# Three reorderings in a fused state-space and feed-forward kernel: low parts before a convolution pair, a state product one slot later, one silu before another

**Trace summary.** The page is one execution under the profiler, slowest core; times in us unless marked ns, Lnnn a source line. Parts: engine busy times, 40 slices in busy tenths (PEclk is TensorE's granted clock), DMA queues, the critical chain, the costliest instruction groups (busy, mean ns, idle before and its releaser), DMA issues. The chain is left out here.

```text
span 357.7 us, 5983 instructions; the slowest of 8 cores (351.3 to 357.7 us)
## 1 busy us (share of the span) xinstructions
PE 327.5 (92%) x2148; PEld 255.0 (71%) x2148; DVE 247.7 (69%) x447; ACT 188.6 (53%) x354; POOL 123.3 (34%) x175
## 2 busy tenths in 40 slices
PE   0788889899999999999999988999998989999994
PEld 0787567686777867777888865554456889999992
DVE  2889968999879977699599536885336364444424
ACT  2486176339643387435652387644154566666631
POOL 3594335104231122312320603421123185555531
PEclk9999899999999999999899999999899999999998
DMA  7997011000500057000530007140873475554101
GB/s 178 289 320 240 24 18 15 0 0 2 177 2 0 0 143 211 0 3 0 67 53 0 21 12 243 37 150 2 238 234 147 153 251 186 176 178 118 60 30 59
DMA packets 21157, 36.11 MB, mean 101 GB/s; under 512 B 4488, under 2 KB 6280, under 8 KB 20616
## 3 DMA queue, kind: packets, MB, share of 16 engines
q1 hardware_dynamic: 19016, 34.42, 31.1%
q0 software_dynamic: 2112, 1.31, 2.9%
HBM read 32.12 MB, written 4.92 MB: 104 GB/s over the span
## 5 line engine op out<-in xcount | busy, mean ns | idle before, releaser
L1092 PE MATMUL first_sum<-xt_hi,w_hi 128*128 128x512 f32 (+2 forms) x116 | 43.6, 376 | 0.5 <-DVE dt_work L855 0.5
L829 DVE SCALAR_TENSOR_TENSOR even_blocks<-raw,scan_vectors,even_blocks 128x256 f32<-128x256 f32 (+1 forms) x84 | 42.4, 570 | 1.7 <-ACT even_blocks L635 1.6
L1092 PE MATMUL first_half<-xt_hi,w_hi 128*128 128x512 f32 (+3 forms) x92 | 37.8, 411 | 5.9 <-DVE xt_lo L814 3.3
L1093 PE MATMUL first_sum<-xt_lo,w_hi 128*128 128x512 f32 (+2 forms) x116 | 39.4, 340 | 0.0
L1094 PE MATMUL first_sum<-xt_hi,w_lo 128*128 128x512 f32 (+2 forms) x116 | 39.4, 340 | 0.0
L829 DVE SCALAR_TENSOR_TENSOR odd_blocks<-raw,scan_vectors,odd_blocks 128x512 f32<-128x512 f32 x54 | 37.6, 760 | 0.1
L499 POOL COPY raw<-halo 128x3 f32<-128x3 f32 x45 | 16.8, 378 | 58.4 <-DVE even_blocks L829 37.3
L1093 PE MATMUL first_half<-xt_lo,w_hi 128*128 128x512 f32 (+3 forms) x92 | 34.3, 372 | 0.0
L1094 PE MATMUL first_half<-xt_hi,w_lo 128*128 128x512 f32 (+3 forms) x92 | 34.2, 371 | 0.0
L505 POOL COPY halo<-raw 128x3 f32<-128x3 f32 x36 | 13.2, 368 | 58.2 <-ACT odd_blocks L635 35.1
L634 ACT ACTIVATE raw<-first_sum 128x512 f32<-128x512 f32 (+1 forms) x28 | 14.0, 499 | 36.4 <-PE first_sum L1094 35.1
(11 more groups left out here) (262 smaller groups left out, 875.9 us busy)
## 6 DMA issues: line engine op xcount, KB each, us to landing
gu_w_raw<-in_w_gate SPq DMA_DIRECT2D x16, 256.0 KB, 4.0
gu_w_raw<-in_w_up SPq DMA_DIRECT2D x16, 256.0 KB, 4.8
dn_w_raw<-rotated_dram SPq DMA_DIRECT2D x16, 256.0 KB, 2.7
u_tiles<-in_u SPq DMA_DIRECT2D x3, 1024.0 KB, 9.8
odd_blocks<-in_w_in SPq DMA_DIRECT2D x10, 256.0 KB, 10.4
odd_blocks<-in_w_out SPq DMA_DIRECT2D x2, 1024.0 KB, 7.8
u_tiles<-in_u SPq DMA_DIRECT2D x2, 512.0 KB, 5.5
z<-in_w_down SPq DMA_DIRECT2D x1, 1024.0 KB, 13.2
```

The costliest lines, as they stand in the source:

```text
L829: ins = nc.vector.scalar_tensor_tensor(acc, raw_at(b, ci)[:, k:k + size], cw[:, t, k:k + 1], acc, ALU.mult, ALU.add)
L1092: nc.tensor.matmul(dst, w_hi[:, n, k, 0:m], hi[:, k], start=(k == 0), stop=False)
L1093: nc.tensor.matmul(dst, w_hi[:, n, k, 0:m], lo[:, k], start=False, stop=False)
```

**Timings so far.**

| | before |
|---|---|
| median of 3 runs | 359.43 us (359.42 to 361.33) |
| the profiled execution's own time | 359.48 us |
| span of the slowest core, and of the fastest | 357.7 us, 351.3 us |
| TensorE busy | 327.5 us (92%) |
| VectorE busy | 247.7 us (69%) |
| ScalarE busy | 188.6 us (53%) |
| GpSimd busy | 123.3 us (34%) |

**Reference program.**

```
xn = layernorm(x)
z, xBC, dt_raw = split(xn @ in_proj_w.T)          # z: 1024, xBC: 1024 + 2*128, dt: 64 heads
xBC = silu(depthwise_conv4(xBC) + conv_b)         # causal, 4 taps
dt = softplus(dt_raw + dt_bias);  A = -exp(A_log)
state = decay * state + B.T @ (weight * x)        # over the tokens, per head
y = C @ state + D * x                             # and the part inside a chunk
x = x + rmsnorm(y * silu(z)) * norm_weight @ out_proj_w.T
x = x + ffn(layernorm(x))
```

**Patch.** Three orders are changed and nothing is added or left out. On VectorE all four low parts of block one's tokens (the second block, index 1, in the code) run before block zero's first convolution pair; before, the pair ran between the first and the second of them. On TensorE the state product of block zero's second tile of 128 tokens comes behind projection 8 of block one and not behind projection 7. On ScalarE the two silus over block four's convolved tiles come before the copy of gate tile 6 and the silu over gate tiles 0 to 5.

```diff
--- before.py
+++ after.py
@@ -754,11 +754,11 @@
                     nc.scalar.activation(em[j % 2][:, r, :], d_ps[n % 2], ACT.Exp).then_inc(dec_exp, 1)
 
 
+            silu(b, C_C, SPLIT + 2)
+            silu(b, SPLIT + 3, NR - 1)
+            copy_z(Z_AMONG)
             act.wait_ge(z_copied, Z_AMONG)
             nc.scalar.activation(z[:, 0:Z_AMONG, :], z[:, 0:Z_AMONG, :], ACT.Silu).then_inc(z_gated, 1)
-            copy_z(Z_AMONG)
-            silu(b, C_C, SPLIT + 2)
-            silu(b, SPLIT + 3, NR - 1)
             for t in range(Z_AMONG + 1, Z_FRONT):
                 copy_z(t)
             act.wait_ge(added, NBK)
@@ -916,12 +916,9 @@
             apply(1, range(2, SUB[1]))
             start_dt(0)
             finish_dt(0)
-            low_part(1, 0)
-            conv(0, 0)
-            low_part(1, 1)
-            low_part(1, 2)
-            low_part(1, 3)
-            for pair in range(1, 5):
+            for k in range(KD):
+                low_part(1, k)
+            for pair in range(5):
                 conv(0, pair)
             weights_to_end(0)
             take_dt(1)
@@ -1204,7 +1201,9 @@
                         dt_rows(b)
                     first = ROWS_AT[b] if b < NBK else 2
                     s = (i - first) // 2
-                    if b and 0 <= s < SUB[b - 1]:
+                    if (b, i) == (1, 8):
+                        add_rows(0, 1)
+                    if b and 0 <= s < SUB[b - 1] and (b, i) != (1, 7):
                         if b < NBK:
                             rows(b - 1, s) if i % 2 == 0 else add_rows(b - 1, s)
                         elif i % 2 == 0:
```

**Effect.** The kernel now needs 1.3% less time.

The changed kernel takes 354.75 us (median of 4 runs, 354.13 to 355.49); the kernel before took 359.59 beside it. The ratio is 0.9867 with a 95% interval of 0.9844 to 0.9889, so it is 1.3% faster, by 4.84 us.

A forecast was written before the change was run, and what follows sets the result against it. TensorE was taken to set the pace where the change acts, waiting only where another engine is late. Gains of 3.6 + 0.6 + 0.8 = 5.0 us off 359.43 gave 354.6 us, between 352.6 and 357.3.

The forecast's parts named there:

- TensorE's wait ahead of block one, with the low clock behind it: Ahead of block one's first matmul: 2.2 us of wait and 1.7 us of low clock go; 3.6 us counted.
- The state product one slot later: Block one, TensorE: its 1.24 us wait for the second weighted tile goes behind a 2.8 us projection; 0.6 us counted.
- Block four's silus ahead of the gates' silu: ScalarE: TensorE's 1.12 us wait for block four's silu goes, a later copy queues behind the gates' silu; 0.8 us counted.
- The 0.3 us that I let come back: Behind block four's silus: the copy queues behind the gates' silu, so 0.8 us is counted of the 1.12 us wait.
- The term counted 1.1 us too high: State product behind projection 8 in block one: claimed to save 0.6 us of TensorE's 1.24 us wait.
- the one counted 0.4 too low: Block four's silus ahead of the gates' silu: claimed to save 0.8 us of TensorE's 1.12 us wait.
- The rival of the prediction: Low clock moves elsewhere, block one gets new waits, only the silu exchange pays: 358.6 us; chance of within 0.5%: 0.11.
- The second half: Block one: VectorE's convolutions end no earlier and hold up evacuations, so TensorE's saved 2.2 us turn into new waits.
- The first half: Behind block one's start: the low stretch of the clock does not vanish but comes elsewhere.

**Why the prediction was right, and where it missed.**

Forecast was 354.6 us, between 352.6 and 357.3, faster; measured 354.75, with a gain of 4.84 us. The forecast gains added up to 5.0 us, which is close, but two of the three were off, one in its sign, and the closeness is in part luck.

**The main cause: TensorE's wait ahead of block one, with the low clock behind it.** With VectorE's order alone changed, the mean span of cores with a mean granted clock above 0.975 fell by 3.1 and 3.0 us in two sets of runs; with all three edits it fell by 4.2. In the kernel before TensorE waited 2.3 us on seven of eight cores for the last of four low parts on VectorE, because a convolution pair of 2.46 us ran between them. With the pair behind them the wait is gone, and the last low part ends when TensorE becomes free. On the eighth core TensorE itself was late, behind an earlier stretch of low clock, and waited 0.8 us. Behind the gap the granted clock had fallen to near half on five of the eight cores, which made block one 43.5 us long there; it took 41.9 on the other three. With the reordering of the low parts alone block one started 2.3 to 2.8 us earlier (mean start 34.4 and 34.9 us instead of 37.2) and took 42.1 us on every core. For a core that had the low clock that makes 2.3 + 1.4 = 3.7 us, for one without it 2.3 - 0.2 = 2.1. The prediction counted 3.6 us, from one core's trace: 2.2 for the wait and 1.7 for the clock, less 0.3 for evacuations that wait for convolutions. This is right for the slowest cores of that execution (357.7, 357.6 and 357.1 us), which all had the low clock, and about 0.6 too much for the average one.

**Does the gap bring the clock down?** With a gap of 2.3 us in place 11 of 15 cores showed a low clock right behind it (in the kernel before and in the one with only the silus exchanged), and the one core with a gap of 0.8 us did not; with the gap closed or filled with throwaway matmuls, 0 of 48 did. So it does, but not each time. Here is a core of the kernel before that was spared, its start of block one and the granted clock behind it:

```profile
35.98 0.45 PE L1092 MATMUL first_half<-xt_hi,w_hi 128*64 128x512 f32 x1 [2.30 <-DVE xt_lo L814]
...
36.00:42.00 6.00, 6.00 (x26) 4.16 (x27) 6.00 (x16) 0.85 (x2) 1.26 (x1) 1.00 0.00 0
```

The two levels of the clock behind the gap are seen in the matmuls themselves. On the slowest core of the kernel before they last 0.63 us and start every 0.43 us where the granted clock is 0.50, and last 0.39 to 0.40 us and start every 0.23 us where it is 1.00; the levels are 1.2 and 2.4 GHz:

```profile
38.41 0.63 PE L1094 MATMUL first_half<-xt_hi,w_lo 128*64 128x512 f32 x1
38.83 0.63 PE L1092 MATMUL first_half<-xt_hi,w_hi 128*64 128x512 f32 x1
...
41.47 0.39 PE L1093 MATMUL first_sum<-xt_lo,w_hi 128*128 128x512 f32 x1
41.70 0.39 PE L1094 MATMUL first_sum<-xt_hi,w_lo 128*128 128x512 f32 x1
```

The Trainium skill, in "TensorE: Matmul & The Clock Gate", part 1, has the monitor that sets this level run freely, not started anew with the kernel; the 11 of 15 agree with that, as the same gap at the same place was punished on some cores and spared on others.

**The state product one slot later was counted as a gain of 0.6 us and costs 0.5 in block one.** The step that failed: I looked only at the wait of 1.24 us in front of the product and took it for granted that the projection in front would cover it. What follows in TensorE's stream are transposes into a bank of PSUM that VectorE must first read for a low part, and on VectorE this low part stands behind the same 1.2 us weighing for which the product waits. While the product stood in front, its 1.9 us covered the low part. Moved away, TensorE waited 1.75 us at the transposes instead of 1.24 at the product. With the product put back in its old place and the other two edits kept, block one took 42.1 us on seven cores and 41.8 on one; with all three edits it took 42.6 on all eight. The mean spans of these two kernels, 351.0 and 350.9 us, do not resolve the 0.5. With the low part put ahead of the weighing the wait fell to 0.60 us and block one to 42.0, which shows that it is this order; a wait of 0.35 us then appeared at the next low part.

**Block four's silus ahead of the gates' silu were counted as 0.8 us and gave 1.2.** TensorE's wait of 1.12 us for them went, as said. The 0.3 us that I let come back, for a copy that queues behind the gates' silu, did not: ScalarE's first copy of the chunk loop waits 0.51 us for TensorE and not for the silu, and it starts 1.55 us behind the chunk loop's first matmul, as before. With this edit alone the stretch from block two to the chunk loop took 131.44 us instead of 132.65, and what follows did not grow.

**The sum.** Measured by stretches a core with the low clock gained 3.7 - 0.5 + 1.2 = 4.4 us, one without it 2.1 - 0.5 + 1.2 = 2.8. Over all cores with a mean clock above 0.975 the mean span fell from 355.1 to 350.9 us, 4.2 us. The gain of 4.84 has an interval of about 0.8 us to either side. The term counted 1.1 us too high and the one counted 0.4 too low partly cancel, and low clock elsewhere plays in: around 250 us it struck one core of eight in the changed kernel's profile and four before, near 172 us six and three. None of the edits is shown to cause either, and both may be chance. It matters for the slowest core, which sets the time: of the 5.4 us between the spans of the two slowest cores 2.1 lie behind the chunk loop's start (143.2 us before, 141.1 after), where the slowest core of the kernel before had a low clock near 250 us and that of the changed kernel had none.

**The rival of the prediction** was that the low clock only moves elsewhere and VectorE's convolutions turn the saved wait into new ones, for 358.6 us. The second half is refuted: 0.2 us came back in block one. The first half is not borne out. The low clock near 172 us did strike more cores of the changed kernel than of the kernel before, six of eight against three; but over all eight profiles it struck 7 of 16 cores with the gap left open and 24 of 48 with it closed or filled, so no move is shown. The mean clock of the cores above 0.975 rose from 0.990 to 0.994. Only where the gap was filled with throwaway work did it stay at 0.990 and the mean span at 356.0 us, so a move is not ruled out there.

**What to carry to other kernels.**

Where the busiest engine waits for the last of several small results, look for a longer operation between them on the other engine that has no reader in a hurry, and put it behind; a gap there can cost its length and a stretch at half clock on top. Before a wait is shifted by moving the instruction that waits, find what the next instruction waits for: if the same engine has to deliver that too, behind the same work, the moved instruction was cover and the wait grows. A clock stretch that is seen on one core is to be counted over all cores before it enters a sum.

**What the chip showed that I had not expected.**

Low clock stretches on TensorE come mostly at the same places of the program: at 37 us, near 172 us and near 250 us, and on single cores at 20 to 28, 218 and 284 us. At the first two each costs 1.5 us, and it hits some of the cores of an execution and not the others, so lengths of a stretch fall on two values (41.9 and 43.5, 132.65 and 134.2, 131.43 and 133.0 us). Near 250 us it costs more on some: from the chunk loop to the end cores with one took 142.3 to 144.0 us, cores with no low clock there 140.5 to 141.9.

What stands ahead of the stretch near 172 us is not only the wait of 0.9 us. On the slowest core of the kernel before TensorE ran twelve matmuls of 4 columns first, so from 171.81 to 174.09 us, 2.3 us, it did next to nothing, although most of that counts as busy time:

```profile
171.81 0.17 PE L1092 MATMUL first_sum<-xt_hi,w_hi 128*128 128x4 f32 x1
...
172.96 0.25 PE L1094 MATMUL first_sum<-xt_hi,w_lo 128*128 128x4 f32 x1
174.09 0.53 PE L1092 MATMUL first_half<-xt_hi,w_hi 128*128 128x256 f32 x1 [0.88 <-DVE dt_work L979]
```

Filling the gap ahead of block one with useless matmuls kept the clock up right behind it on eight cores of eight, and no shorter kernel was measured.
